# Moving layer 3's weights and bias, the parts of x2, the side chunk's taps and gates, and a table load in a convolution and feed-forward kernel

## The edit

In the list of VectorE, the three instructions that make layer 3's weights move from slot 11 to slot 10, right behind the coefficients and ahead of that slot's taps; the bias sum moves from the end of slot 12 to its beginning. TensorE's bias matmuls move from behind slot 12's convolution block to between its low and its high matmuls. The parts of x2 get four buffers instead of two and are made in slots 10 to 25 instead of 11 to 26. The taps of the side chunk are spread anew over slots 8 to 22, with 9 and 21 holding two and 10, 11 and 12 holding 1, 1 and 0 instead of 2, 2 and 2. The side chunk's shifts and gates move one slot ahead. A square root of a spare column stands at the end of slot 9 of ScalarE, so that its table is loaded there.

```diff
@@ -51,6 +51,7 @@
     UNITS_PER = C // 4
     EARLY = B - 2
     STAGES = 4
+    PARTS = 4
     STATS_END = 2048
     assert UNITS_PER == TAIL and B > 3 and EARLY * TAIL * 6 <= STATS_END
 
@@ -103,7 +104,7 @@
         masked = gate[:, 0:PAIRS * REACH].rearrange("p (t o) -> p t o", t=PAIRS)
 
         t_out = sb("t_out", [P, 2, 2, N])
-        part = sb("part", [P, 2, 2, N], F32R)
+        part = sb("part", [P, PARTS, 2, N], F32R)
 
         tapped = gate[:, PAIRS * BAND:PAIRS * BAND + 9 * P].rearrange("p (t o) -> p t o", t=9)
 
@@ -198,6 +199,7 @@
         gtot = sb("gtot", [P, 1])
         attn = sb("attn", [P, 1])
         attn_warm = sb("attn_warm", [P, 1])
+        sqrt_warm = sb("sqrt_warm", [P, 1])
 
 
         filt_landed = sem("filt_landed")
@@ -366,6 +368,7 @@
         PW2_AT = 1
         LN2_AT = PW2_AT + TAIL // 2
         FFN_AT = LN2_AT + 3
+        PARTS_AT = FFN_AT - 2
         LN1_AT = SLOTS - 7
         SPILL = FFN_AT + TAIL + 2 - SLOTS
         SPLIT_AT = SLOTS - BLOCKS
@@ -383,8 +386,8 @@
         SIDE_FIRST_AT = SIDE_AT + len(SIDE_PIECES)
         TAP_ROWS = CHUNK_ROWS // 2
         SIDE_TAPS = [(t, h) for t in range(1, 9) for h in range(2)]
-        TAPS_AT = {8: 1, 9: 1, 10: 2, 11: 2, 12: 2, 13: 1, 14: 1, 15: 1, 17: 1, 18: 1, 19: 1, 21: 1, 22: 1}
-        SIDE_T_AT = SLOTS - 1 - BLOCKS
+        TAPS_AT = {8: 1, 9: 2, 10: 1, 11: 1, 13: 1, 14: 1, 15: 1, 16: 1, 17: 1, 18: 1, 19: 1, 20: 1, 21: 2, 22: 1}
+        SIDE_T_AT = SLOTS - 2 - BLOCKS
         assert sum(TAPS_AT.values()) == len(SIDE_TAPS)
 
         def side_window(t, h):
@@ -724,7 +727,7 @@
 
                 n = b * TAIL + j
                 pool.wait_ge(x2_hi_ready, n + 1)
-                pool.tensor_tensor(part[:, j % 2, 1, :], res[:, j * N:(j + 1) * N], part[:, j % 2, 0, :],
+                pool.tensor_tensor(part[:, j % PARTS, 1, :], res[:, j * N:(j + 1) * N], part[:, j % PARTS, 0, :],
                                    ALU.subtract).then_inc(x2_parts, 1)
                 pool.wait_ge(x2_parts, n + 1)
 
@@ -733,8 +736,8 @@
 
             def batch(b, conv, tail, nxt):
                 for i in slots_of(conv):
-                    if tail and 0 <= i - FFN_AT + 1 < TAIL:
-                        x2_lo(b - 1, i - FFN_AT + 1)
+                    if tail and 0 <= i - PARTS_AT < TAIL:
+                        x2_lo(b - 1, i - PARTS_AT)
                     following = (b, i // BLOCKS + 1) if i < SPLIT_AT else (b + 1, 0)
                     if conv and i < SPLIT_AT or nxt and i >= SPLIT_AT:
 
@@ -996,7 +999,7 @@
                         for half in range(2):
                             lanes = slice(C * half, C * half + C)
                             mm = nc.tensor.matmul(bank[5 + half][:, :], w3_part[lanes, wt, :],
-                                                  part[lanes, j % 2, dt, :], start=(t == 0), stop=(t == 2))
+                                                  part[lanes, j % PARTS, dt, :], start=(t == 0), stop=(t == 2))
                             if t == 2:
                                 mm.then_inc(u_done, 1)
 
@@ -1025,18 +1028,18 @@
                                 pe.wait_ge(sum_ready, (b - 2) * TAIL + TAIL - 2)
                             nc.tensor.matmul(side_bank[:, 4:5], wsca[:, :], gtot[:, :], start=True,
                                              stop=True).then_inc(sca_done, 1)
+                        if tail and i == FFN_AT:
+
+                            pe.wait_ge(ln2_ready, b)
+                            for o in range(2):
+                                mm = nc.tensor.matmul(norm_bank[:, 8 + o:9 + o], wbd3[:, o, :], ln2ab[:, 1:2],
+                                                      start=True, stop=True)
+                            mm.then_inc(b3_done, 1)
 
                     if conv:
                         conv_block(b, i, between)
                     else:
                         between()
-                    if tail and i == LN2_AT + 3:
-
-                        pe.wait_ge(ln2_ready, b)
-                        for o in range(2):
-                            mm = nc.tensor.matmul(norm_bank[:, 8 + o:9 + o], wbd3[:, o, :], ln2ab[:, 1:2],
-                                                  start=True, stop=True)
-                        mm.then_inc(b3_done, 1)
                     if tail and i == PW2_AT:
                         pe.wait_ge(w2_ready, b)
                     if b > 1 and i < SPILL:
@@ -1247,9 +1250,9 @@
             def x2_hi(b, j):
 
                 act.wait_ge(x2_ready, b * TAIL + TAIL)
-                if j >= 2:
-                    act.wait_ge(u_done, (b * TAIL + j - 1) * 2)
-                nc.scalar.activation(part[:, j % 2, 0, :], res[:, j * N:(j + 1) * N],
+                if j >= PARTS:
+                    act.wait_ge(u_done, (b * TAIL + j - PARTS + 1) * 2)
+                nc.scalar.activation(part[:, j % PARTS, 0, :], res[:, j * N:(j + 1) * N],
                                      ACT.Copy).then_inc(x2_hi_ready, 1)
 
             def ffn_block(b, j):
@@ -1267,8 +1270,8 @@
 
             def batch(b, conv, tail, nxt):
                 for i in slots_of(conv):
-                    if tail and 0 <= i - FFN_AT + 1 < TAIL:
-                        x2_hi(b - 1, i - FFN_AT + 1)
+                    if tail and 0 <= i - PARTS_AT < TAIL:
+                        x2_hi(b - 1, i - PARTS_AT)
                     if nxt and i == LN1_AT + 2:
                         act.wait_ge(ln1_ready, b + 2)
                         norm_chunk(b + 1, 0)
@@ -1284,6 +1287,9 @@
                         act.wait_ge(attn_ready, b)
                         nc.scalar.activation(wbd2_b[:, :], wbd2[:, :], ACT.Copy,
                                              scale=attn[:, :]).then_inc(w2_ready, 1)
+                    if tail and i == LN2_AT:
+
+                        nc.scalar.activation(sqrt_warm[:, :], swap[:, 0:1], ACT.Sqrt)
                     if tail and i == LN2_AT + 1:
                         sqrt_var(b - 1)
                     if tail and FFN_AT <= i < FFN_AT + TAIL:
@@ -1699,6 +1705,10 @@
                     if (conv and i < SPLIT_AT or nxt and i >= SPLIT_AT) and i % BLOCKS == 0:
                         if following[1] == 0:
                             zero_row(*following)
+                    if tail and i == FFN_AT:
+                        dve.wait_ge(b3_done, b)
+                        nc.vector.tensor_tensor(bias3[:, :], norm_bank[:, 8:10], col[:, PW3B1:PW3B2 + 1],
+                                                ALU.add).then_inc(w3_ready, 1)
                     if conv and 0 <= i - SIDE_T_AT - 1 < BLOCKS:
                         side_gate(b, i - SIDE_T_AT - 1)
                     if conv:
@@ -1721,7 +1731,7 @@
                         halves_stats()
                     if tail and i == LN2_AT + 1:
                         norm_coefs(b - 1)
-                    if tail and i == LN2_AT + 2:
+                    if tail and i == LN2_AT + 1:
                         nc.vector.tensor_scalar(w3_rows_b[:, :], w3_rows[:, :], ln2ab[:, 0:1], None,
                                                 ALU.mult).then_inc(w3_ready, 1)
                         dve.wait_ge(w3_ready, 4 * b - 3)
@@ -1729,10 +1739,6 @@
                         dve.wait_ge(w3_ready, 4 * b - 2)
                         nc.vector.tensor_tensor(w3_part[:, 1, :], w3_rows_b[:, :], w3_part[:, 0, :],
                                                 ALU.subtract).then_inc(w3_ready, 1)
-                    if tail and i == LN2_AT + 3:
-                        dve.wait_ge(b3_done, b)
-                        nc.vector.tensor_tensor(bias3[:, :], norm_bank[:, 8:10], col[:, PW3B1:PW3B2 + 1],
-                                                ALU.add).then_inc(w3_ready, 1)
                     if tail and 0 <= i - FFN_AT - 2 < TAIL:
                         add_ffn(b - 1, i - FFN_AT - 2)
                     if conv:
```

## The computation

```python
y = ln2d(x, ln1_w, ln1_b)          # mean and variance over the whole image, per channel
y = pw(y, pw1_w, pw1_b)            # 1x1, 64 -> 128 channels
y = dwconv3(y, dw_w, dw_b)         # 3x3 per channel
y = simple_gate(y)                 # first 64 channels * last 64 channels
s = y.mean(axis=(2, 3), keepdims=True)
y = y * sigmoid(pw(s, sca_w, sca_b))
x = x + beta1 * pw(y, pw2_w, pw2_b)          # x2
y2 = ln2d(x, ln2_w, ln2_b)
y2 = simple_gate(pw(y2, pw3_w, pw3_b))       # layer 3
return x + beta2 * pw(y2, pw4_w, pw4_b)
```

## The kernel as it stood

| What | us |
|---|---|
| Median of 3 runs | 4095.32 |
| The profiled execution's own time | 4096.84 |
| Its span in the profile | 4095.0 |
| TensorE busy, whole span | 3906.3 (95%) |
| VectorE busy, whole span | 2702.8 (66%) |
| ScalarE busy, whole span | 2642.1 (65%) |
| GpSimd busy, whole span | 1336.1 (33%) |
| TensorE busy in the pass from 2220 to 2372 | 144.91 of 152.00, granted clock 0.98 |
| TensorE from 2230 to 2235, 2235 to 2238, 2238 to 2241 | 2.23, 2.60 and 0.00 busy |
| Nine L959 matmuls, from 2245.32, clock 1.00 | 2.37 |
| ACT_TABLE_LOAD for the square root, at 2223.39 | 1.28 |
| L1252, a rounded part of x2 on ScalarE | 0.63 |
| L727, a remainder of x2 on GpSimd, at 2239.26 | 1.30 |
| L1674, two side taps, at 2232.67 | 3.62 |

### Profiler output for the unedited kernel

How to read it: one execution, slowest core, us unless ns; L and a number is a source line. 1 busy time by engine, 2 the same in 40 slices (tenths; PEclk the granted TensorE clock), 3 DMA queues, 4 the chain that set the end, 5 groups by cost and what they waited for, 6 DMA issues and landing times.

```text
span 4095.0 us, 124074 instructions
## 1 busy us (share of the span) xinstructions
PE 3906.3 (95%) x48276; PEld 3044.2 (74%) x48276; DVE 2702.8 (66%) x4559; ACT 2642.1 (65%) x3897; POOL 1336.1 (33%) x1037
## 2 busy tenths in 40 slices
PE   7999999999999998999999999999999999999996
PEld 7999999999999997666666666666666666666662
DVE  7566666666666665676676676676676676676676
ACT  4777777777777775565665665665665665665663
POOL 3111111111111112443443443443443443443442
PEclk9999999999999999999999999999999999999998
DMA  2354444444444445644544544544544544544532
GB/s 66 87 139 131 131 131 131 132 132 131 132 132 131 132 131 137 151 99 102 137 103 100 137 108 99 135 104 100 134 104 100 137 102 100 140 100 99 140 75 72
DMA packets 366617, 479.09 MB, mean 117 GB/s; under 512 B 30304, under 2 KB 292704, under 8 KB 343904
## 3 DMA queue, kind: packets, MB, share of 16 engines
q1 hardware_dynamic: 363504, 476.47, 46.8%
q10 hardware_dynamic: 2928, 0.24, 0.0%
HBM read 342.39 MB, written 134.22 MB: 116 GB/s over the span
## 4 chain that ended last, share of the span: by engine, by line
PE 86%; DVE 6%; ACT 4%; issue 2%; POOL 1%; DMA 0%; SPq 0%; DVEq 0%; ACTq 0%; POOLq 0%
PE bank L959 20%; PE bank L767 19%; PE bank L759 13%; PE bank L945 11%; PE bank L752 6%; PE bank L998 5%; PE bank L978 5%; PE bank L987 5%; ACT rawc L1098 2%; DVE side_acc L1674 2%; PE bank L1013 1%; DVE gate L1650 1%; DVE gate L1621 1%; PE bank L951 1%; POOL split L718 1%
## 5 line engine op out<-in xcount | busy, mean ns | idle before, releaser
L959 PE MATMUL bank<-split,w_hi 128*128 128x512 f32 x4032 | 1083.8, 414 | 0.0
L718 POOL TENSOR_TENSOR split<-rawc,split 64x640 fp32r<-64x640 f32 (+1 forms) x448 | 696.4, 1554 | 853.0 <-ACT split L1109 829.2
L1427 DVE TENSOR_TENSOR gate<-gate,bank 128x512 f32<-128x512 f32 x1024 | 635.2, 683 | 499.0 <-ACT gate L1133 498.8
L959 PEld LDWEIGHTS bank<-split,w_hi 128*128 128x128 f32 x4032 | 748.4, 195 | 174.0 <-issue 22.1
L767 PE MATMUL bank<-t_out,gate 128*64 128x67 f32 x24576 | 798.4, 223 | 2.2 <-ACT gate L1142 2.2
L767 PEld LDWEIGHTS bank<-t_out,gate 128*64 128x64 f32 x24576 | 762.3, 136 | 35.4 <-issue 1.5
L759 PE MATMUL bank<-t_out,res 64*128 64x134 f32 x8192 | 776.0, 278 | 1.9 <-DVE gate L1427 1.9
L1621 DVE SCALAR_TENSOR_TENSOR gate<-bank,col_o,t_gate 64x512 f32<-64x512 f32 x448 | 332.7, 743 | 659.3 <-ACT t_gate L1201 543.6
L1201 ACT ACTIVATE t_gate<-bank,col_o 64x512 f32<-64x512 f32 x448 | 306.3, 684 | 674.5 <-PE bank L959 670.2
L759 PEld LDWEIGHTS bank<-t_out,res 64*128 64x128 f32 x8192 | 725.6, 188 | 19.8 <-issue 2.1
L671 POOL TENSOR_TENSOR res<-res,rawc 128x512 f32<-128x512 f32 x256 | 268.5, 1049 | 1256.1 <-PE bank L752 1247.8
(11 more groups left out here) (159 smaller groups left out, 3450.0 us busy)
## 6 DMA issues: line engine op xcount, KB each, us to landing
rawc<-l_out SPq DMA_DIRECT2D x192, 576.0 KB, 7.4
res<-in_x SPq DMA_DIRECT2D x256, 256.0 KB, 3.0
l_out<-res SPq DMA_DIRECT2D x256, 256.0 KB, 2.3
stage<-l_out SPq DMA_DIRECT2D x512, 128.0 KB, 2.8
res<-l_out SPq DMA_DIRECT2D x128, 512.0 KB, 6.9
out_y<-t_out SPq DMA_DIRECT2D x256, 256.0 KB, 3.2
rawc<-l_out SPq DMA_DIRECT2D x32, 544.0 KB, 6.4
side_x<-l_out SPq DMA_DIRECT2D x32, 288.0 KB, 4.8
```

The lines of the kernel that those rows point to most:

```text
L718: pool.tensor_tensor(low, rawc[lanes, slot, half * HALF_ROWS + lo:half * HALF_ROWS + hi, :], low, ALU.subtract).then_inc(split_done, 1)
L959: mm = nc.tensor.matmul(acc[:, :], w_hi[:, t, :], window(slice(0, P), i % 2, t), start=False, stop=(t == 8), skip_group_check=True)
L1427: nc.vector.tensor_tensor(zc, zc, Z_BANKS[2 * i + c][:, :], ALU.max).then_inc(z_ready, 1)
```

## Forecast, written ahead of the run

TensorE was taken to bound the kernel, losing time to waits and the lower clock. A pass: 8.8 - 0.7 - 2.2 - 1.0 + 0.6 = 5.5 us, times 15 is 82; less a little, 4020 us, range 3985 to 4055.

## Timing with the edit

Run time went down by 1.1%.

The changed kernel takes 4049.68 us (median of 4 runs, 4047.36 to 4050.7), against 4095.69 us for the kernel before in the same comparison. The ratio is 0.9888, with a 95% interval of 0.9871 to 0.9905: 46 us won, inside the forecast range, though 75 were forecast. The profiled execution's span is 4048.6 us.

What follows compares the result with a forecast made beforehand.

Steps and rivals of the forecast that it cites:

- The wait for the weights goes: Slots 12 and 13: TensorE's 41.8 us wait for weights, about 2.8 us a pass, should go, with weights out from behind the taps.
- The wait for the first gate shrinks to 0.7 us: Before L998: of about 3.4 us a pass, 0.7 us stays, since ScalarE's slot 12 still does its gate and split first.
- The late split costs 2.2 us, and 1 us of clock behind it: GpSimd makes the first remainder before the split's last two pieces; TensorE waits about 2.2 us, the clock loses 1 us.
- "A little" for the fuller VectorE slots: Taken off the 82 us gain for tighter VectorE slots, with two taps in slot 21; forecast 4020 us.
- The clock's loss of 2.6 us a pass before: Slots 13, 14 and L998 of the kernel before: matmuls slowed behind the waits, some 2.6 us lost a pass.
- The earlier side gates give 0.6 us a pass: Wait for gtot: earlier side gates may give 0.6 us of its 0.8 us.

## Looking back

### Why the prediction was right in kind, and the gain smaller than it said

The main cause of the 46 us: TensorE's matmuls ran at the full clock for more of the time. The same 48276 matmuls took 42.2 us less, and the idle time fell by 4.2 us only. Before the change TensorE stood still twice in neighbouring slots of each pass, about 2.8 us for the weights of layer 3 and 3.4 for the first feed-forward gate, and the clock fell behind these waits in each of the 15 passes. The change takes both away, because in VectorE's list the weights no longer stand behind slot 11's gate, nor the bias and the first gate behind the side chunk's taps. As much waiting comes back in shorter pieces (103.0 us in the 15 passes, against 102.2 before), and behind these the clock fell in eight passes only.

Moved alone, the taps bring 23 us (4097.73 to 4074.51) and the weights and bias 27 us (4097.73 to 4070.23). With both, and with the side gates and the table load moved, but the parts of x2 left as they were, the kernel took 4027.99 us, 68 us below before. Making the parts two slots ahead then gives 22 us back, which leaves 4049.68.

Point by point:

- **The wait for the weights goes.** Right: 41.8 us in the trace before, none after. The reason given, that the weights come out from behind the taps, was not the one that counted. In the kernel before, slot 10's two taps had ended and VectorE then stood idle for 1.37 us until ScalarE, busy with a norm of 2.31 us and a part of x2, had made the copy for slot 11's gate; the weights began behind that gate (the rows below). With the taps moved alone the wait for the weights stayed, 2.89 us. What took it away was the place ahead of slot 11's gate. It could help only so far by itself: with the weights and bias moved alone, the wait for the first gate grew from 3.4 to 5.08 us.
- **The wait for the first gate shrinks to 0.7 us.** It shrank from 3.4 to 1.27. What the forecast named as the reason, ScalarE's slot 12, holds: the copy of the block's half starts at 2073.39, behind ScalarE's gate copy and its split.
- **The late split costs 2.2 us, and 1 us of clock behind it.** Right in place and size: 2.08 us, by GpSimd making the first remainder ahead of the split's last two pieces. The clock's loss is 3.91 - 2.39 = 1.5 us where it comes, and it comes in eight of the 15 passes (seven times behind this wait, once behind a gate), 0.8 us a pass. What was not seen is that this wait partly hides another: with the remainder put behind the split it fell to 0.41 us, the wait for the first gate rose to 2.10, and the kernel gained 12 us, not the 15 x 2.9 = 43 that wait and clock add up to.
- **"A little" for the fuller VectorE slots.** This is the term that was mis-sized most. The forecast took off some 7 us. In one pass of the kernel after TensorE waits 4.6 us for gates, in five waits; 1.27 of them are slot 13's, and the rest, 3.3 us, or 50 us over 15 passes, is the price of taps in slots 13 to 22. With the taps back in their old slots the number of waits for gates in the 15 passes fell from 74 to 15. The last rows of this section show why: with slot 17's tap beside a split piece, the tap takes 2.45 us and TensorE waits 1.29.
- **The clock's loss of 2.6 us a pass before.** Too small. It was read from one pass; the pass ahead of it has 4.1 us. This error went the other way: the forecast won 2.6 - 1.0 = 1.6 us a pass from the clock, and the whole program's matmuls became 42.2 us shorter, 2.8 us a pass.
- **The earlier side gates give 0.6 us a pass.** The trace agrees: the wait for gtot fell by 9.3 us, 0.6 a pass. No run moved them alone.

Together: the forecast took 3.9 us a pass from the waits (6.2 less 0.7 and 2.2, and 0.6 for gtot) and 1.6 from the clock, and 0.5 off for the taps: 5.0. Over the 15 passes the traces have 4.2 / 15 = 0.3 us less idle time and 42.2 / 15 = 2.8 us less busy time a pass: 3.1, or 46 us. The waiting came out 3.1 us worse, by the 0.6 for the first gate and the 2.8 for the small waits (3.3 less the 0.5 taken off) in the main, and the clock 1.2 us better. That the time lies inside the range is thus partly luck, since two errors of opposite sign made up for a part of each other: without the 15 x 1.2 = 18 us more from the clock it would have been about 4068 us, outside.

Timeline of the kernel before, slots 10 and 11 of the pass that lost 4.1 us:

```profile
2072.87 2.48 DVE L1674 SCALAR_TENSOR_TENSOR side_acc<-side_y,dwc,side_acc 128x1024 f32<-128x1024 f32 x2 [0.16 <-DVE ln2ab L1611]
...
2073.16 2.31 ACT L1098 ACTIVATE rawc<-rawc,ln1ab 128x2304 f32<-128x2304 f32 x1
...
2076.72 0.74 DVE L1621 SCALAR_TENSOR_TENSOR gate<-bank,col_o,t_gate 64x512 f32<-64x512 f32 x1 [1.37 <-ACT t_gate L1201]
...
2077.40 0.27 DVE L1725 TENSOR_SCALAR w_rows_b<-w_rows,ln2ab 128x128 f32<-128x128 f32 x1
```

The early table load was no cause either way: without it the kernel took 4050.43 us, the same as with it.

Timeline of the kernel after, slot 17 of the pass:

```profile
2094.26 1.41 POOL L721 TENSOR_TENSOR split<-rawc,split 64x640 fp32r<-64x640 f32 x1 [2.38 <-ACT split L1112]
2094.30 2.45 DVE L1680 SCALAR_TENSOR_TENSOR side_acc<-side_y,dwc,side_acc 128x1024 f32<-128x1024 f32 x1
...
2096.67 1.50 DVE L1656 SCALAR_TENSOR_TENSOR gate<-bank,bias,t_gate 64x512 f32<-64x512 f32 x2
...
2098.32 0.96 PE L1001 MATMUL bank<-part,w_part 64*128 64x512 f32 x6 [1.29 <-DVE gate L1656]
2099.10 2.29 PE L948 MATMUL bank<-split,w_lo 64*128 64x512 f32 x18
```

The tap starts beside GpSimd's instruction and takes 2.45 us instead of 1.27; the gate's two halves follow it, and TensorE waits for them. The matmuls behind the wait of 1.29 us run at the full clock (2.29 us).

In the kernel that has all but the parts, 68 us are 17 more than the 23 and 27 of the two moves alone. In the traced executions the difference is 10 us (spans of 4095.0 us before, 4072.0 and 4067.0 with one move, 4034.2 with all but the parts). It lies in the waiting: either move alone left TensorE idle for longer (192.6 and 194.1 us, against 188.7), since the wait that it did not touch stayed or grew; with all but the parts it was idle for 179.5, where the wait for gtot accounts for 9 us. The gains from the clock overlap instead: 26.9 and 33.4 us less busy time alone, 51.6 together. The other 7 us were not found in the traces.

What stays open: the bias was not moved without the weights, nor the side gates by themselves. Nor was it tried whether taps spread otherwise would cost fewer small waits.

### What to carry to other kernels

Work that fills idle time (here the taps) is not free where it stands ahead of a chain in an in-order list: put the chain first and the filler behind its last link, and judge by all the slots that it moves to. Where an engine's idle time is split between one long wait and several short ones, read the clock behind each, and in all the repetitions of a pass and not in one; here the total idle time hardly changed and the busy time carried the gain. Before taking a wait's full price as the gain, look for the next one that stands behind it, and price instructions of VectorE and GpSimd as they run beside each other, not alone.

### What the runs showed of the hardware

**The clock behind waits.** Longer waits are more often followed by the lower clock, but the same wait does not always have the same result. In 14 of the 15 passes of the kernel after, the wait for the split is 2.05 to 2.09 us. Behind it the 18 low matmuls took 3.78 to 3.92 us in seven passes and 2.40 in the other seven. Two of them:

```profile
2064.64 3.91 PE L948 MATMUL bank<-split,w_lo 64*128 64x512 f32 x18 [2.08 <-POOL split L721]
...
3567.40 2.40 PE L948 MATMUL bank<-split,w_lo 64*128 64x512 f32 x18 [2.08 <-POOL split L721]
```

Where each pass had a wait of 2.9, 5.1 or 6.2 us, or two of about 2.8 and 3.4, the granted clock fell to half in all 15. With the first remainder put behind the split, 2.04 to 2.12 us for the first gate (2.92 in one pass), it fell in 12; without the spare square root, with waits of 1.7 to 1.9 us, in seven; with the parts of x2 as before, about 0.4, 1.15 and 0.9 us in slots 12 to 14 and 1.3 behind them, in none, although these three waits add up to as much as 0.41 and 2.10. What decides between two passes with the same wait no run shows. The lower level is 1.2 instead of 2.4 GHz: six L1001 took 1.65 us instead of 0.96, and in the kernel before the granted clock from 2235 to 2238 was 0.66 on average, between both levels. The Trainium skill, in "TensorE: Matmul & The Clock Gate", section "What's actually happening", says that the clock is at full speed when the engine has been busy and at half when it has been idle. These rows agree in kind.

**VectorE and GpSimd together.** A side tap takes 1.27 us alone and 2.45 beside a GpSimd instruction; two take 2.52 or up to 3.98. GpSimd's split pieces took 1.46 us each in one place and 1.9 in another, 2.93 and 3.81 for two. Even an addition on one column, 0.16 us otherwise, took 1.43 us and ended where GpSimd's piece did (2063.50 + 1.43 = 2064.93, against 2061.10 + 3.81 = 2064.91). The Trainium skill, in "GPSIMD Engine Reference", section "8. Key points", says that GpSimd shares its SBUF interfaces with VectorE, with contention for instructions with two SBUF inputs. The taps are such, and the trace agrees; that one such instruction waits until the other engine's has ended is what the row with 1.43 us (in the kernel without the spare square root) suggests, and no run tested it by itself.
